# Row sums of a quantised softmax, taken from turned scores and summed over keys by TensorE

**Trace summary.** How to read it: one execution, slowest core, us unless ns; L and a number is a source line. 1 busy time by engine, 2 the same in 40 slices (tenths; PEclk the granted TensorE clock), 3 DMA queues, 4 the chain that set the end, 5 groups by cost and what they waited for, 6 DMA issues and landing times. The chain is left out here.

```text
span 7984.6 us, 175662 instructions
## 1 busy us (share of the span) xinstructions
PE 6188.7 (78%) x58872; PEld 3975.0 (50%) x58872; DVE 4228.6 (53%) x8016; ACT 3578.4 (45%) x9034; POOL 2280.8 (29%) x3324
## 2 busy tenths in 40 slices
PE   3688878888788899999999883237784227699999
PEld 2455545554233567777777652124452114444455
DVE  4078867776788213443444466667655766621111
ACT  0156644443455113443444347986425996511111
POOL 0056644443455000000000245531244541111110
PEclk8789988888555899999999995559996559999999
DMA  4400011111000451111111122322233322200000
GB/s 140 137 1 0 0 26 40 39 41 34 9 0 0 140 192 49 36 37 39 37 37 36 54 93 102 112 86 72 77 131 112 110 92 73 78 6 12 9 9 12
DMA packets 353752, 461.48 MB, mean 58 GB/s; under 512 B 119680, under 2 KB 229312, under 8 KB 353376
## 3 DMA queue, kind: packets, MB, share of 16 engines
q1 hardware_dynamic: 353632, 459.90, 18.6%
HBM read 264.71 MB, written 195.05 MB: 58 GB/s over the span
## 5 line engine op out<-in xcount | busy, mean ns | idle before, releaser
L2049 ACT ACTIVATE junk<-ps,bias,const 128x128 bf16<-128x128 f32 x2048 | 959.3, 1348 | 6.2 <-DVE bias L2003 6.2
L2049 ACT ACTIVATION_READ_ACCUMULATOR junk<-ps,bias,const 128x1 f32 x2048 | 937.2, 1094 | 0.0
L2078 PE MATMUL ps<-kT,qT 32*128 32x128 bf16 x2048 | 155.4, 302 | 676.0 <-ACT qT L2062 440.1
L1985 POOL TENSOR_SCALAR nat<-nat,const 128x288 f32<-128x288 f32 x384 | 546.7, 1433 | 406.2 <-DMA nat<-qkv_dram 390.5
L2313 PE MATMUL ps<-actT,wu 128*128 128x512 f32 x1152 | 515.9, 600 | 3.4 <-ACT actT L2295 3.4
L2078 PEld LDWEIGHTS ps<-kT,qT 32*128 32x128 bf16 x2048 | 88.1, 125 | 743.2 <-ACT junk L2049 702.6
L2286 ACT ACTIVATE gel<-ps,bu 128x512 f32<-128x512 f32 x144 | 92.0, 684 | 806.0 <-PE ps L2320 806.0
L2000 DVE TENSOR_REDUCE negm<-ps 128x8 f32<-128x1024 f32 x256 | 313.5, 1225 | 254.8 <-PE ps L2078 254.4
L2599 POOL COPY row<-x 128x288 f32 (+1 forms) x128 | 54.8, 429 | 1295.2 <-PE ps L2711 1294.9
L351 POOL TENSOR_TENSOR row<-row,gain 128x288 f32<-128x288 f32 x320 | 254.2, 794 | 512.4 <-DVE row L346 512.4
L2652 ACT ACTIVATE P<-ps 128x2048 f32<-128x2048 f32 x128 | 240.5, 1879 | 352.3 <-PE ps L2695 352.3
(11 more groups left out here) (286 smaller groups left out, 15951.2 us busy)
## 6 DMA issues: line engine op xcount, KB each, us to landing
qkv_dram<-nat SPq DMA_DIRECT2D x128, 432.0 KB, 2.4
nat<-qkv_dram SPq DMA_DIRECT2D x128, 432.0 KB, 3.3
v_dram<-vs SPq DMA_DIRECT2D x96, 512.0 KB, 3.0
q_dram<-hd SPq DMA_DIRECT2D x128, 384.0 KB, 2.4
hd<-q_dram SPq DMA_DIRECT2D x128, 256.0 KB, 2.6
kt_dram<-ks SPq DMA_DIRECT2D x96, 256.0 KB, 2.2
hv<-v_dram SPq DMA_DIRECT2D x128, 136.0 KB
hd<-v_dram SPq DMA_DIRECT2D x64, 256.0 KB, 2.7
```

Of the source, the lines that this page charges most:

```text
L1985: last = g.tensor_scalar(r, r, const[:, 3 + m:4 + m], const[:, 8 + m:9 + m], ALU.mult, ALU.max)
L2049: last = act.activation(junk[:, n, :], ps[:, 2 * h + b_, 128 * c:128 * c + 128], ACT.Exp, bias=bias[:, u, n:n + 1], scale=const[:, 6:7], a ...
L2078: last = pe.matmul(ps[:, j, 128 * c:128 * c + 128], qT[r, u, c, :], kT[r, u, c, :], start=True, stop=True, skip_group_check=True)
```

**Old kernel.**

| what | value |
|---|---|
| profiled execution, its own time | 7986.38 us |
| its span | 7984.6 us |
| mean granted clock of TensorE | 0.845 |
| TensorE busy | 6188.7 us (78%) |
| VectorE busy | 4228.6 us (53%) |
| ScalarE busy | 3578.4 us (45%) |
| GpSimd busy | 2280.8 us (29%) |
| L2049, exponents of `row_sums` | 2048, busy 959.3 us |
| L2049, accumulator readouts | 2048, busy 937.2 us |
| L2078, scores of `row_sums` on TensorE | 2048, busy 155.4 us, idle before them 676.0 us |
| L1985, lower clip on GpSimd | 384, busy 546.7 us, mean 1433 ns |

**Computes.**

```python
def _fake_quant(x, n_bits, always_zero=False):
    levels = float(2 ** n_bits - 1)
    if always_zero:
        delta = jnp.max(x) / levels
        zp = 0.0
    ...
    xq = jnp.clip(_ste_round(x / delta) + zp, 0.0, levels)
    return (xq - zp) * delta

def _quant_attention(x, ctx, Wq, Wk, Wv, Wo, bo):
    ...
    q = _fake_quant(q, NBITS)
    k = _fake_quant(k, NBITS)
    v = _fake_quant(v, NBITS)
    scores = jnp.einsum('bhqd,bhkd->bhqk', q, k) * scale
    probs = jax.nn.softmax(scores, axis=-1)
    probs = _fake_quant(probs, SMBITS, always_zero=True)
    out = jnp.einsum('bhqk,bhkd->bhqd', probs, v)
    ...
```

**Modification.**

`row_sums` is written anew; `project` and `attention` stay. The scores are made twice. The first product, with queries on the partitions, is read by VectorE alone, which takes the negated maxima of all 16 heads in one reduction. GpSimd splits these maxima into three bf16 parts and writes them into three spare columns of each query slot; the keys hold ones there. The queries are turned again with these columns, and the second product, with keys on the partitions, comes out with the maximum already subtracted. ScalarE takes the exponents of eight heads at once, with no bias and no accumulator. TensorE multiplies a matrix of ones by the exponents, so that the sums over the keys stand in a PSUM bank, repeated on 32 partitions; ScalarE copies them and TensorE turns them back. ScalarE copies queries and keys where VectorE copied the keys before, VectorE does one of the three lower clips, four buffers hold the rounded batches, and the pipeline is one batch deeper. The load and store loops on the queue are changed to match. They are left out here, and so are removed lines, which stand in the listing above.

```diff
         def row_sums(const, parts):
+
+            def rounds(eng, body):
+
+                def flags(i):
+                    return [0 <= i + d < B for d in (4, 3, 2, 1, 0, -1)]
+                for i in range(-4, 4):
+                    body(i, i % 4, *flags(i))
+                with eng.Fori(0, (B - 8) // 4) as r:
+                    for u in range(4, 8):
+                        body(r * 4 + u, u % 4, True, True, True, True, True, True)
+                for i in range(B - 4, B + 1):
+                    body(i, i % 4, *flags(i))
+
...
+                hd = sb(st, "hd", [128, 4, 3 * H, HP], BF16)
+                qT = sb(st, "qT", [128, 4, 128], BF16)
+                kT = sb(st, "kT", [128, 4, 4, 128], BF16)
+                mT = sb(st, "mT", [128, 4, 128], BF16)
+                left = sb(st, "left", [128, 4, 4])
+                P = sb(st, "P", [128, 2, 16, 128])
+                ones = sb(st, "ones", [128, HP])
+                sT = sb(st, "sT", [128, 512])
...
                     @block.gpsimd
                     def _(g):
+                        g.memset(ones[:], 1.0)
...
+                        def body(i, z, N4, N, F, S, A, T_):
+                            k, y = i + 1, (z + 1) % 4
+                            if N:
+                                g.wait_ge(*qkv_in.after(i + 3))
                                 hold(g)
...
+                                for m in range(2):
+                                    r = nat[:, (z + 1) % 2, C * m:C * m + C]
                                     last = g.tensor_scalar(r, r, const[:, 3 + m:4 + m], const[:, 8 + m:9 + m], ALU.mult, ALU.max)
                                 last.then_inc(clip_lo.up(), 1)
...
+                            if S:
+                                col = hd[:, y, 0:H, D:D + 3].rearrange("p (c j) d -> p j c d", j=4)
+                                g.wait_ge(*maxed_all.after(k))
+                                hold(g)
+                                g.wait_ge(*qk_turned.after(k))
+                                hold(g)
+                                g.wait_ge(*qkv_out2.after(k))
+                                hold(g)
+                                g.tensor_copy(col[:, :, :, 0], at(negs, k)).then_inc(part1.up(), 1)
+                                g.wait_ge(*part1.after(k))
+                                hold(g)
+                                g.tensor_tensor(left[:], at(negs, k), col[:, :, :, 0], ALU.subtract).then_inc(part2.up(), 1)
+                                g.wait_ge(*part2.after(k))
+                                hold(g)
+                                g.tensor_copy(col[:, :, :, 1], left[:]).then_inc(part3.up(), 1)
+                                g.wait_ge(*part3.after(k))
+                                g.tensor_tensor(col[:, :, :, 2], left[:], col[:, :, :, 1], ALU.subtract).then_inc(parted.up(), 1)
+                        rounds(g, body)
...
+                        def body(i, z, N4, N, F, S, A, T_):
+                            k = i + 1
                             if S:
...
+                                v.wait_ge(*scores_all.after(k))
+                                v.tensor_reduce(at(negs, k), ps[:, 0:4, :].rearrange("p j (c k) -> p j c k", c=4), X, ALU.max,
+                                                negate=True).then_inc(maxed_all.up(), 1)
+                            if N:
+                                j = i + 3
+                                v.wait_ge(*qkv_in.after(j))
+                                r = nat[:, (z + 1) % 2, 2 * C:3 * C]
+                                v.tensor_scalar(r, r, const[:, 5:6], const[:, 10:11], ALU.mult, ALU.max).then_inc(clip_v.up(), 1)
                                 v.wait_ge(*clip_lo.after(j))
                                 for m in range(3):
...
+                                    r = nat[:, (z + 1) % 2, C * m:C * m + C]
+                                    if m == 2:
+                                        v.wait_ge(*clip_v.after(j))
                                     last = v.tensor_scalar(r, r, const[:, 11 + m:12 + m], MAGIC, ALU.min, ALU.add)
                                 last.then_inc(clip_hi.up(), 1)
                                 v.wait_ge(*clip_hi.after(j))
...
+                                if later(j, 4):
+                                    v.wait_ge(*top_turned.after(j - 4))
+                                    v.wait_ge(*qkv_out2.after(j - 4))
+                                v.tensor_scalar(hd[:, (z + 3) % 4, :, 0:D], nat[:, (z + 1) % 2, :].rearrange("p (h d) -> p h d", d=D),
+                                                MAGIC, None, ALU.subtract).then_inc(ints.up(), 1)
                             if T_:
...
+                                v.wait_ge(*o_turned.after(i - 1))
+                                v.tensor_copy(at(sums, i - 1), ps[:, 7, :].rearrange("p (c s r) -> p s c r", s=4, r=HP)[:, :, :, 0]
+                                              ).then_inc(sums_kept.up(), 1)
+                        rounds(v, body)
...
                     @block.scalar
                     def _(act):
...
+                        def exp(i, z, h):
+                            act.wait_ge(*scores_t.after(i, h))
                             if later(i, 2):
...
+                                act.wait_ge(*summed.after(i - 2))
+                            act.activation(P[:, z % 2, 8 * h:8 * h + 8, :].rearrange("p n q -> p (n q)"),
+                                           ps[:, 4:6, :].rearrange("p b q -> p (b q)"), ACT.Exp,
+                                           scale=const[:, 6:7]).then_inc(probs.up(), 1)
+
+                        def body(i, z, N4, N, F, S, A, T_):
+                            f = i + 2
+                            if T_:
+                                act.wait_ge(*summed.after(i - 1))
+                                if later(i - 1, 1):
+                                    act.wait_ge(*o_turned.after(i - 2))
+                                act.copy(sT[:], ps[:, 6, :]).then_inc(o_up.up(), 1)
                             if A:
...
+                                act.wait_ge(*top_turned.after(i))
+                                if later(i, 1):
+                                    act.wait_ge(*scores_t.after(i - 1))
+                                act.copy(mT[:].rearrange("p c q -> p (c q)"), psb(7)[:, 0:512]).then_inc(top_up.up(), 1)
+                                exp(i, z, 0)
+                            if F:
+                                act.wait_ge(*qk_turned.after(f))
+                                if later(f, 1):
+                                    act.wait_ge(*scores_all.after(f - 1))
+                                act.copy(qT[:].rearrange("p c q -> p (c q)"), psb(6)[:, 0:512])
+                                if later(f, 4):
+                                    act.wait_ge(*scores_t.after(f - 4))
+                                act.copy(kT[:, (z + 2) % 4].rearrange("p c q -> p (c q)"), psb(6)[:, 512:1024]).then_inc(qk_up.up(), 1)
                             if A:
...
+                                exp(i, z, 1)
+                        rounds(act, body)
...
                     @block.tensor
                     def _(pe):
...
+                        pe.wait_ge(step, init)
+
+                        def score_t(i, z, h):
                             for c in range(4):
                                 for j in (2 * h, 2 * h + 1):
...
+                                    r = slice(32 * j, 32 * j + D + 3)
+                                    last = pe.matmul(ps[:, 4 + j % 2, 128 * c:128 * c + 128], kT[r, z, c, :], mT[r, c, :],
                                                      start=True, stop=True, skip_group_check=True)
...
+                            last.then_inc(scores_t.up(), 1)
+
+                        def body(i, z, N4, N, F, S, A, T_):
+                            k, f = i + 1, i + 2
+                            if S:
+                                pe.wait_ge(*qk_up.after(k))
+                                if later(k, 1):
+                                    pe.wait_ge(*maxed_all.after(i))
+                                for c in range(4):
+                                    for j in range(4):
+                                        r = slice(32 * j, 32 * j + D)
+                                        last = pe.matmul(ps[:, j, 128 * c:128 * c + 128], qT[r, c, :], kT[r, (z + 1) % 4, c, :],
+                                                         start=True, stop=True, skip_group_check=True)
+                                last.then_inc(scores_all.up(), 1)
+                            if T_:
+                                pe.wait_ge(*probs.after(i - 1))
+                                for m in range(4):
+                                    last = pe.matmul(ps[32 * m:32 * m + HP, 6, :], ones[:],
+                                                     P[:, (z + 1) % 2, 4 * m:4 * m + 4, :].rearrange("p n q -> p (n q)"),
```

(124 more changed lines are left out.)

**Predicted.** ScalarE was taken to bound the row-sum passes at 7.45 us per batch. A ring of 5.9 us plus 0.8 us handovers, 6.7 us, saves 0.75 us x 128, 96 us, less a few for filling: 7890 us, range 7770 to 7990.

**Effect.** The edit saved 0.9% of the run time.

The kernel takes 7903.98 us, the median of 3 executions (7903.91 to 7915.3), against 7983.38 us: the ratio is 0.991, with a 95% interval of 0.9887 to 0.9932. It is faster by 79 us. The profiled execution took 7915.3 us, so its trace shows 71 of these 79 us.

A forecast was written before the change was run, and what follows sets the result against it.

The forecast's parts named there:

- the ring's terms: Row-sum batch: ones product 1.0, two copy pairs 2 x 0.59 each, scores 0.5, two exponents 1.0 each, handovers 0.8 us.
- ScalarE bounds the passes: Row-sum passes before: ScalarE busy throughout, 7.45 us per batch; its own work falls to about 4.3 us.
- a ring takes over: Row sums, new order: dependent steps between ScalarE and TensorE, so no engine sets the time alone; 6.7 us per batch.
- The ring is about 6.7 us: Each row-sum batch: steps of about 5.9 us plus some 0.8 us for handovers, against 7.45 us before.
- the ones product at 1.0 us: TensorE's row sums in the ring: 2,048 columns at the full clock, about 1.0 us, its clock rising most of the way.
- The other terms: Ring without the ones product: two copy pairs 2 x 0.59 each, scores 0.5, two exponents 1.0 each, handovers 0.8 us.
- five handovers: In the ring between ScalarE and TensorE: passing from step to step, estimated at some 0.8 us per batch.
- An exponent of 1024 takes 1.0 us: ScalarE, two per batch: each about 1.0 us, taken from one of 2048 elements at 1.88 us.
- The way to the other side: Clock stays 0.50, ones product 2.0 us, transposes and scores double: ring 8.3 us, time 8095 us; chance of slower 0.16.
- Filling the deeper pipeline: Row-sum pipeline, deeper than before: its filling returns a few us of the 96 us gain.

**Why the prediction was right.**

The main cause of the outcome: ScalarE's sixteen small exponents and readouts per batch no longer set the pace, but a ring of dependent steps between ScalarE and TensorE does, and it is 6.79 us long where ScalarE had needed 7.45 us. The ring goes from the second exponent of a batch to the product of ones that sums it, to ScalarE's copies of these sums and of the turned queries, to the turned scores of the next batch, to its first exponent, to the copies of a later batch's queries and keys, and to its second exponent. The 0.66 us saved, times 128 batches, is 84 us (82 us with the mean over all batches, 0.64 us); 79 us were measured, from 7983 to 7904 us. The forecast of 7890 us came this near by luck in part, since two large errors in the ring's terms cancelled.

- *ScalarE bounds the passes, and its relief is the source of the gain.* Right. With nothing changed but two wide exponents, with a constant scale and without sums, in place of the sixteen small ones, the old kernel fell from 7979.92 to 7713.61 us. So the relief alone, in the old order and without any row sums, was worth 266 us, until VectorE, busy 276 of 300 us, became the limit at 5.5 us per batch.
- *The gain will not be ScalarE's whole relief, since a ring takes over.* Right, and this is why 79 us and not some 266 us came. The sums, once a by-product of the exponents, now are a product on TensorE and a copy on ScalarE, one behind the other and both ahead of the next batch's copy of turned queries and its scores. With the waits of TensorE filled with useless transposes the ones product fell from 1.93 to 1.06 us and the kernel from 7904 to 7792 us, which is 0.87 us x 128. VectorE work of 1.24 us more per batch left the time at 7902 us. So neither VectorE nor TensorE's amount of work sets it.
- *The ring is about 6.7 us.* Right in sum (6.79 us), wrong in its terms. I had the ones product at 1.0 us, since TensorE has more to do and its clock should rise. The clock did rise, from 0.50 to between 0.70 and 0.74 on the mean of long stretches, but not where it counted: it was 1.00 in TensorE's two waits (0.80 and 0.60 us without a matmul) and in the scores right behind them, and 0.50 throughout every ones product. Measured 1.93 us, 0.93 us too little in my sum. The other terms were too large by about as much: with the handovers I had 5.7 us for them, and they took 4.86 us. I had estimated 0.8 us for five handovers; the ring has four from one engine to the other, 0.29 us together, and at four other places ScalarE begins its next instruction some 0.1 us before the one before has ended, which gives 0.44 us back. The two errors happened to cancel.
- *An exponent of 1024 takes 1.0 us.* It took 1.12 us: half of a 2048-wide one leaves out the cost that does not shrink with the width, and the 2048-wide one had its scale as a constant, where this one reads it from a tile. Two of them make 0.25 us in the ring, which the handovers covered too. The Trainium skill (ScalarE: Activation LUTs, What ACT_TABLE_LOAD costs) gives 186 ns plus 0.833 ns per element, and 93 ns for each operand of one value per partition that is given by a pointer, an estimate of 1.13 us here; the trace agrees with 1125 ns on the mean.
- *The way to the other side, 8.3 us per batch at a clock of 0.50.* It did not come, and by an estimate would not have: with the exponents in bf16 the clock was 0.50 all the time, and the batch took 5.82 us with a product of 0.62 us. With the f32 product's 1.93 us instead, 1.31 us more, that is 7.1 us and not 8.3 us, still under the 7.45 us of before: even at the low clock the transposes and scores fit beside the exponents, but for about 0.1 us before the product.
- *Filling the deeper pipeline returns a few us.* Each pass was some 35 us shorter in the trace, where 64 batches x 0.64 us are 41 us, so about 6 us per pass were given back. That they are the filling and emptying of the deeper pipeline was not tested.

**What to carry to other kernels.**

When work is taken off the engine that is full, look for the ring of steps that the new order closes, and add it up with the handovers: two engines that are busy 60% and 77% can still set the time together. A step of TensorE inside such a ring is to be priced at the clock that it will have at that very place, and not at the mean of the stage: here the scores right behind a wait ran at 1.00 and the ones product at 0.50, in a stage of 0.70 to 0.74. Extra work on an engine outside the ring was free here, as its wait shrank, and useless TensorE work inside its waits even paid.

**What the hardware showed that was not expected.**

The same f32 product of ones took 1.93 us at a granted clock of 0.50 and 1.06 us at 1.00, and sixteen unused transposes in two waits of TensorE per batch were enough to hold the clock at 0.99 to 1.00 through both passes; they gave 112 us. The bf16 product, which gave 137 us, and the filled waits were not tried together. The Trainium skill (TensorE: Matmul & The Clock Gate, HAM oscillation — how this bites in real kernels) tells of a loop whose short bursts of matmuls are parted by waits for a DMA of several microseconds: the engine is throttled again in each wait, and each burst starts at the low clock. This case agrees in that the clock kept falling to 0.50 turn after turn, but its waits were only 0.6 to 0.9 us long, and the clock was still 1.00 in them and in the work right behind them; it fell some 0.5 us behind the second wait, so that the product of ones paid.

Shorter TensorE work lowered the clock: with the ones product in bf16 it was 0.50 throughout, with 250 us of matmul records in 300 us, while it was 1.00 with 238 us of records in the kernel with filled waits. A busy share made of slow matmuls does not tell of a high clock.

The four quarters of the ones product, each 32 columns wide, overlap: in bf16 four records of 608 ns each took 0.62 us together. The Trainium skill (TensorEngine Tiling (Array Packing), Available Configurations) counts four tiles for 128 rows by 32 columns; the trace agrees.
